# Token tiles loaded as whole rows in groups of four and turned on TensorE, with fewer issues a tile and the scatters spread over the steps

**Profile.** One profiled execution on the slowest core, in us unless ns is written; L12 is line 12 of the kernel. 1 busy time (PEld: TensorE's weight loads), 2 busy tenths in 40 slices (PEclk: granted clock), 3 DMA queues, 4 the chain that ended last, 5 costly groups with the idle time before them and its releaser, 6 DMA issues.

```text
span 457.2 us, 13776 instructions
## 1 busy us (share of the span) xinstructions
PE 360.8 (79%) x5363; PEld 179.0 (39%) x5363; DVE 244.4 (53%) x653; ACT 299.1 (65%) x524; POOL 222.7 (49%) x267
## 2 busy tenths in 40 slices
PE   5788999700999996967878679695895968969996
PEld 5456333200322453533434335252452525534424
DVE  8897867501248454832558316483164832739084
ACT  1366989600899995756757558476493865839882
POOL 8546517677000275455645547456275545736100
PEclk9789999955799997989989889799797988979999
DMA  6467996311024253444444534444444444453311
GB/s 149 98 175 203 204 296 172 103 52 36 2 76 107 36 114 85 93 109 90 114 93 100 115 77 110 92 101 103 89 103 102 94 114 99 86 125 84 99 45 48
DMA packets 78451, 47.92 MB, mean 105 GB/s; under 512 B 33724, under 2 KB 72828, under 8 KB 78369
## 3 DMA queue, kind: packets, MB, share of 16 engines
q1 hardware_dynamic: 70833, 41.68, 36.3%
q0 software_dynamic: 6640, 4.69, 7.3%
q10 hardware_dynamic: 912, 0.66, 0.7%
HBM read 34.17 MB, written 13.02 MB: 103 GB/s over the span
## 4 chain that ended last, share of the span: by engine, by line
SPq 29%; PE 28%; DVE 12%; issue 10%; POOL 7%; ACT 7%; DMA 6%; ACTq 0%; DVEq 0%; POOLq 0%
SPq L487 11%; PE ps L1395 10%; PE ps L1318 8%; POOL xslot_dram L653 7%; ACT probs L794 6%; DMA b_ring<-b_dram 3%; SPq L492 3%; DVE ps L969 3%; DVE xn_row L857 3%; PE ps L1342 3%; DMA k_aug<-far_dram 2%; SPq L405 2%; SPq L501 2%; SPq L497 2%; SPq L493 2%
## 5 line engine op out<-in xcount | busy, mean ns | idle before, releaser
L794 ACT ACTIVATE probs<-ps 128x512 f32<-128x512 f32 x384 | 203.6, 607 | 101.3 <-DVE ps L969 95.9
L1395 PE MATMUL ps<-q_aug,k_aug 128*32 128x512 bf16 x2048 | 169.8, 405 | 47.7 <-ACT probs L794 26.2
L1318 PE MATMUL ps<-probs,v_aug 128*32 128x512 f32 x1024 | 141.5, 630 | 0.7 <-ACT probs L794 0.7
L1395 PEld LDWEIGHTS ps<-q_aug,k_aug 128*32 128x32 bf16 x2048 | 52.7, 100 | 166.9 <-ACT probs L794 72.5
L969 DVE SCALAR_TENSOR_TENSOR ps<-ps,ndelta,toep 128x256 f32<-128x256 f32 (+2 forms) x160 | 74.6, 514 | 43.4 <-PE ps L1395 42.3
L969 DVE SCALAR_TENSOR_TENSOR ps<-ps,toep 128x384 f32<-128x384 f32 (+2 forms) x160 | 65.2, 453 | 49.8 <-PE ps L1395 48.8
L798 ACT ACTIVATE probs<-ps 128x1024 f32<-128x1024 f32 x64 | 63.6, 1026 | 25.8 <-PE ps L1395 25.7
L665 POOL DMA_INDIRECT sum_dram<-ytok,meta x39 | 61.9, 1586 | 36.8 <-DVE ytok L1109 27.1
L681 POOL TENSOR_TENSOR room<-room,gv_sb 128x256 f32<-128x256 f32 x39 | 28.8, 738 | 81.9 <-ACT room L802 81.9
L1356 PE MATMUL ps<-w_ring,hid 128*32 128x128 f32 x624 | 27.6, 301 | 34.3 <-DMA b_ring<-b_dram 34.2
L1342 PE MATMUL ps<-room,w_ring 128*32 128x128 f32 x1248 | 44.4, 287 | 0.0
(11 more groups left out here) (139 smaller groups left out, 239.5 us busy)
## 6 DMA issues: line engine op xcount, KB each, us to landing
w_ring<-in_w_t SPq DMA_DIRECT2D x39, 256.0 KB, 2.7
w_ring<-in_w_t SPq DMA_DIRECT2D x39, 128.0 KB
q_aug<-parts_dram SPq DMA_DIRECT2D x144, 32.0 KB
k_aug<-parts_dram SPq DMA_DIRECT2D x48, 96.0 KB
toep<-ext_dram SPq DMA_DIRECT2D x4, 768.0 KB, 4.0
parts_dram<-room SPq DMA_DIRECT2D x8, 384.0 KB, 3.2
xslot_dram<-free_row SPq DMA_DIRECT2D x1, 2535.0 KB, 15.1
room<-xslot_dram SPq DMA_DIRECT2D x156, 16.0 KB, 1.9
```

What stands on the lines that cost most here:

```text
L794: act.activation(p[:, j2 * CHUNK:(j2 + 1) * CHUNK], ps[:, 2 * (h % 2) + j2, :], ACT.Exp, scale=QSCALE).then_inc(probs_ready, 1)
L1318: last = mm(ps[32 * h:32 * h + VROW, PV_BANKS[c], :], v_aug[:, b * BLOCKS + j, at:at + VROW], probs[:, (g % 2) * HG + h, j2 * CHUNK:(j2 + ...
L1395: last = mm(ps[strip:strip + 32, 2 * (h % 2) + j2, :], k_aug[:, h, j * P + strip:j * P + strip + 32], q_aug[:, h, c * CHUNK:(c + 1) * CHUN ...
```

**Starting point.**

- time, median of 3 runs: 458.93 us
- the profiled execution: its time, its span: 459.01 us, 457.2 us
- TensorE busy: 360.8 us (79%)
- ScalarE busy: 299.1 us (65%)
- VectorE busy: 244.4 us (53%)
- GpSimd busy: 222.7 us (49%)
- chain that ended last: SyncE's queue, TensorE, VectorE: 29%, 28%, 12%
- of it L487 (token loads), L1395 (scores), L1318 (values): 11%, 10%, 8%
- 32 scatters (L653), mean of one on GpSimd: 966 ns
- TensorE busy and granted clock, 95 to 105 us: 0.00 us, 0.50
- 120 to 135 us: 14.55 us, 1.00
- 200 to 300 us: 78.99 us, 0.90
- 300 to 400 us: 82.36 us, 0.90

**Task.**

```python
xn = layernorm(x)                                    # x: (2, 1024, 128), float32
# attention
q, k, v = split(xn @ W_qkv + b_qkv)                  # 16 heads of 8
scores = q @ k.T / sqrt(8) + rel_bias[clip(i - j + 128, 0, 256)]
attn_out = softmax(scores) @ v @ W_out + b_out
# experts: top 2 of 8, weights by a softmax over the two
gout = xn @ Wg.T
topv, topi = top_k(gout, 2)
comb = one_hot(topi) weighted by softmax(topv)
h = silu(xn @ W1[e].T + b1[e]) * (xn @ W2[e].T + b2[e])     # 256 wide
moe_out = sum over e of comb[e] * (h @ W3[e].T + b3[e])
return x + attn_out + moe_out
```

**Change tried.** Tokens: instead of four loads a tile that turn 32-column strips on the way, and a load of the two meta columns, one DMA brings whole rows of four tiles; TensorE turns a tile by four strip products with the identity into PSUM, and VectorE copies it to xT instead of transposing it. Weights: one value load of the expert number a tile serves both weight loads, and w3 has a ring of eight. Biases: the three bf16 parts of b3 of all experts are loaded once, and a one-hot column per tile picks the row in expert_out. Scatters: they stand in the steps (0, 5) to (1, 5) among GpSimd's other work. Two pieces at the front change place: the far rows are filled by ScalarE, and the clearing of v_aug waits for the first normalised blocks.

```diff
+SCATTER = {(0, 5): (0, range(0, 6)), (0, 6): (0, range(6, 9)), (0, 7): (0, range(9, 12)), (1, 0): (0, range(12, 16)),
+           (1, 1): (1, range(0, 3)), (1, 2): (1, range(3, 6)), (1, 3): (1, range(6, 9)), (1, 4): (1, range(9, 12)),
+           (1, 5): (1, range(12, 16))}
-METAS = GROUPS
+GROUP = 4
+METAS = 3 * GROUP
+W3S = 2 * RING
...
+            sp.dma_start(b3_rows[0:PARTS * EXPERTS, :], b3_dram.rearrange("a e f -> (a e) f")).then_inc(ld_b3, 16)
...
-            def load_tokens(m, r):
-                rows = xslot_dram[ds(m * P, P), :]
-                if going(m, METAS):
-                    sp.wait_ge(summed, 16 * (m - METAS + 1))
-                sp.dma_start(meta[:, m % METAS, :], rows[:, D:XCOLS]).then_inc(tok_loaded[r], 16)
-                for b in range(P // 32):
-                    sp.dma_start(xtok[32 * b:32 * (b + 1), r, :].rearrange("j (a i) -> j a i", i=32),
-                                 rows[:, 32 * b:32 * (b + 1)].rearrange("(a j) i -> j a i", j=32)).then_inc(tok_loaded[r], 16)
+            def load_tokens(n):
+                tiles = range(n * GROUP, min((n + 1) * GROUP, ETILES))
+                rows, done = xslot_dram[tiles[0] * P:(tiles[-1] + 1) * P, :], tok_loaded[n % 2]
+                if n >= 2:
+                    sp.wait_ge(tile_turned, (n - 1) * GROUP)
+                if n >= METAS // GROUP:
+                    sp.wait_ge(summed, 16 * (tiles[0] - METAS + GROUP))
+                sp.dma_start(xrow[:, tiles[0] % METAS:tiles[0] % METAS + len(tiles), :],
+                             rows.rearrange("(t p) c -> p t c", p=P)).then_inc(done, 16)
             def load_weights(m, r):
                 e = sp.value_load(expert_i[0:1, ds(m, 1)], min_val=0, max_val=EXPERTS - 1)
                 sp.dma_start(w12_ring[:, r, :], w12_t[ds(e, 1), :, :].rearrange("e p f -> (e p) f")).then_inc(w12_loaded[r], 16)
-            def load_output_weights(m, r):
-                e = sp.value_load(expert_i[0:1, ds(m, 1)], min_val=0, max_val=EXPERTS - 1)
-                if going(m, RING):
-                    sp.wait_ge(y_done, m - RING + 1)
-                sp.dma_start(w3_ring[:, r, :, :], w3_t[:, ds(e, 1), :, :].rearrange("p e f d -> p (e f) d")).then_inc(w3_loaded[r], 16)
-                sp.dma_start(b3_ring[0:PARTS, r, :], b3_dram[:, ds(e, 1), :].rearrange("a e d -> a (e d)")).then_inc(w3_loaded[r], 16)
+                if going(m, W3S):
+                    sp.wait_ge(y_done, m - W3S + 1)
+                sp.dma_start(w3_ring[:, m % W3S, :, :], w3_t[:, ds(e, 1), :, :].rearrange("p e f d -> p (e f) d")).then_inc(w3_loaded[r], 16)
...
-            for k in range(TOPK):
-                if k == 1:
+            def scatter(k, tiles):
+                if k == 1 and 0 in tiles:
                     pool.wait_ge(scattered, 16 * TILES)
                     pool.tensor_copy(xn_row[:, :, D + 1], wtop[:, :, 1]).then_inc(weights_ready, 1)
                     pool.wait_ge(weights_ready, 2)
-                for t in range(TILES):
+                for t in tiles:
                     pool.indirect_dma_start(out=xslot_dram, out_offset=bass.IndirectOffsetOnAxis(ap=slot[:, k, t:t + 1], axis=0),
                                             in_=xn_row[:, t, :], in_offset=None).then_inc(scattered, 16)
...
                 if g == 6:
                     normalise(it, 0)
+                if (it, g) in SCATTER:
+                    scatter(*SCATTER[it, g])
...
-                dve.transpose(xT[:, buffer_of(g, 0, 2), :], xtok[:, r, :]).then_inc(tile_turned, 1)
+                dve.tensor_copy(xT[:, buffer_of(g, 0, 2), :], ps_xT).then_inc(tile_turned, 1)
...
+            def turn_tile(m):
+                n = m // GROUP
+                pe.wait_ge(tok_loaded[n % 2], 16 * (n // 2 + 1))
+                if going(m, 3):
+                    pe.wait_ge(y_saved, m - 2)
+                for strip in range(0, P, 32):
+                    last = mm(ps_xT[strip:strip + 32, :], xrow[:, m % METAS, strip:strip + 32], ident, start=True, stop=True,
+                              tile_position=(0, strip))
+                last.then_inc(turn_ready, 1)
...
-                    last = mm(ps_y[strip:strip + 32, :], twos[:, 0:32], b3_ring[:, r, :],
+                    last = mm(ps_y[strip:strip + 32, :], hot_cols[:, m - DRAIN, :], b3_rows[:],
...
                     if h == 0 and going(m, 2):
                         expert_out(m, g)
+                    if h == 0 and going(m, 0):
+                        turn_tile(m)
```

More of the change, by code:

```diff
@@ L174, in layer_kernel @@
         free_row = sb("free_row", [P, XCOLS])
-        meta = sb("meta", [P, METAS, 2])
+        xrow = sb("xrow", [P, METAS, XCOLS])
+        meta = xrow[:, :, D:XCOLS]
         wqkv_sb = sb("wqkv_sb", [P, 3 * D])
@@ L178, in layer_kernel @@
         w12_ring = sb("w12_ring", [P, RING, GV])
-        w3_ring = sb("w3_ring", [P, RING, FT, D])
-        b3_ring = sb("b3_ring", [P, RING, D], BF16)
+        w3_ring = sb("w3_ring", [P, W3S, FT, D])
+        b3_rows = sb("b3_rows", [P, D], BF16)
+        hot_cols = sb("hot_cols", [P, ETILES, 32], BF16)
+        own = sb("own", [P, EXPERTS])
         bqk_sb = sb("bqk_sb", [P, 2])
@@ L192, in layer_kernel @@
         ones = sb("ones", [P, P], BF16)
-        twos = sb("twos", [P, P], BF16)
         k_aug = sb("k_aug", [P, HG, SEQ], BF16)
@@ L237, in layer_kernel @@
         b3_p = sb("b3_p", [EXPERTS, PARTS, D], BF16)
-        diag = sb("diag", [EXPERTS, 2, EXPERTS])
-        range_e = sb("range_e", [EXPERTS, 2])
-        tile_hot = sb("tile_hot", [EXPERTS, 2, ETILES])
+        diag = sb("diag", [P, 2, EXPERTS])
+        range_e = sb("range_e", [P, 2])
+        tile_hot = sb("tile_hot", [P, 2, ETILES])
         absmax = sb("absmax", [P, 2, NCH])
@@ L254, in layer_kernel @@
         at = 2 * TOK
-        xtok = room[:, at:at + RING * D].rearrange("p (r d) -> p r d", r=RING)
-        at += RING * D
         xT = room[:, at:at + 2 * P].rearrange("p (r d) -> p r d", r=2)
@@ L259, in layer_kernel @@
         tanh_g = room[:, at:at + 2 * DFF].rearrange("p (r d) -> p r d", r=2)
-        at += 2 * DFF
-        gated = room[:, at:at + 2 * DFF].rearrange("p (r d) -> p r d", r=2)
+        gated = sb("gated", [P, 2, DFF])
         qk_r = probs[:, 0:2, :].rearrange("p n (s t) -> p n s t", s=2)
@@ L282, in layer_kernel @@
         PROJ_BANKS = 6, 5
-        ps_y, ps_b12 = ps[:, TILE_BANK, P:2 * P], ps[:, TILE_BANK, 0:GV // P * ETILES]
+        ps_xT, ps_y, ps_b12 = ps[:, TILE_BANK, 0:P], ps[:, TILE_BANK, P:2 * P], ps[:, TILE_BANK, 0:GV // P * ETILES]
         ld_x = [sem(f"ld_x{i}") for i in range(NCH)]
         ld_wqkv, ld_bqk, ld_bv, ld_bo, ld_rel = sem("ld_wqkv"), sem("ld_bqk"), sem("ld_bv"), sem("ld_bo"), sem("ld_rel")
-        ld_wg, ld_b123, ld_wo = sem("ld_wg"), sem("ld_b123"), sem("ld_wo")
+        ld_wg, ld_b3, ld_b123, ld_wo = sem("ld_wg"), sem("ld_b3"), sem("ld_b123"), sem("ld_wo")
         ld_toep, ld_toep_rest = sem("ld_toep"), sem("ld_toep_rest")
@@ L326, in layer_kernel @@
         pv_done, pv_saved, o_rcp_ready, o_normed = sem("pv_done"), sem("pv_saved"), sem("o_rcp_ready"), sem("o_normed")
-        tok_loaded = [sem(f"tok_loaded{i}") for i in range(RING)]
+        tok_loaded = [sem(f"tok_loaded{i}") for i in range(2)]
         w3_loaded = [sem(f"w3_loaded{i}") for i in range(RING)]
@@ L333, in layer_kernel @@
         y_done, y_saved = sem("y_done"), sem("y_saved")
-        ids_ready, weights_ready, sum_stored, summed = sem("ids_ready"), sem("weights_ready"), sem("sum_stored"), sem("summed")
+        turn_ready, ids_ready, weights_ready, sum_stored, summed = sem("turn_ready"), sem("ids_ready"), sem("weights_ready"), sem("sum_stored"), sem("summed")
         sum_loaded = [sem(f"sum_loaded{i}") for i in range(NCH)]
@@ L465, in _ @@
                 load_toep(hg * HG, (hg + 1) * HG, ld_toep_rest)
+            sp.wait_ge(b3_stored, 16)
+            sp.wait_ge(b3_clear, 1)
+            sp.dma_start(b3_rows[0:PARTS * EXPERTS, :], b3_dram.rearrange("a e f -> (a e) f")).then_inc(ld_b3, 16)
             def next_rows(it, g):
@@ L508, in step @@
                     sp.wait_ge(experts_ready, 1)
-                    sp.wait_ge(b3_stored, 16)
-                    sp.wait_ge(b3_clear, 1)
                     for r in range(RING - 1):
@@ L515, in step @@
                     sp.wait_ge(scattered, 16 * TOPK * TILES)
-                    for r in range(RING - 1):
-                        load_tokens(r, r)
+                    load_tokens(0)
+                if m >= 1 and m % GROUP == 1 and m // GROUP + 1 <= (ETILES - 1) // GROUP:
+                    load_tokens(m // GROUP + 1)
                 if going(m, 1 - RING):
[L519 to L523, removed]
+                    if m >= 0:
                         if going(m, 1):
@@ L527, in step @@
                         load_weights(m + RING - 1, buffer_of(g, 1 - RING, RING))
-                if going(m, -1):
-                    load_output_weights(m + 1, buffer_of(g, -1, RING))
                 if it < ITERS - 1:
```

(52 more changed lines are left out.)

**After the run.** Run time went down by 21.8%.

The kernel after takes 359.39 us, the median of 4 runs (357.99 to 359.47), against 459.24 us for the kernel before beside it: 0.7823 of the time, with a 95% interval of 0.7792 to 0.7854. The profiled execution took 357.99 us with a span of 356.2 us, 101.0 us shorter than the 457.2 us of before.

What follows compares the result with a forecast made beforehand. The prediction took VectorE's standstill behind GpSimd's scatters and SyncE's issue queue in the expert stage as the bounds: 459 - 26 - 65 = 368, plus 2 for new waits, gives 370 us, 8 times in 10 between 360 and 390.

Steps and rivals of the forecast that it cites:

- both main terms: VectorE's standstill behind GpSimd's scatters, 26 us saved, and SyncE's issue queue in the expert stage, 65 us saved.
- The direction: Whole kernel: faster by over 0.5% at 0.97, within 0.5% at 0.01, slower by over 0.5% at 0.02.
- the main cause: Expert stage: SyncE's issue queue sets the 6.99 us step; the change takes away more than 3 us of queue time.
- that term: Expert stage, 36 steps: from 6.99 to 5.2 us each, 187 us in all, 65 us less.
- my 0.1 to 0.2 us: Expert stage: time that the strip products and the copy out of PSUM add to a step.
- The occasional waits of TensorE: Expert stage: GpSimd, at some 4.4 us a step, adds occasional waits, allowed for within the 5.2 us step.
- the further 2 us that I set aside for new waits: Whole kernel: 2 us added to the sum of 368 us for new waits, giving 370 us.
- The standstill behind the scatters: VectorE waits 25.9 us for GpSimd, which issues 32 scatters in a row; spreading them saves 26 us almost whole.
- the work moved at the front changes 2 us at most: Front of the kernel: the moved work changes the time by 2 us at most; nothing entered the sum.
- The rival of the forecast: Expert stage: transfers set 6.99 us, and the TensorE-PSUM-VectorE path costs 0.8 us in 37 steps: 463 us; slower by over 0.5%: 0.02.

**Why the prediction was wrong, with both main terms right.**

**The direction and the main cause hold.** Most of the 101 us between the two profiled executions came from the expert stage, where the steps went at the pace of SyncE's queue of DMA issues: before, that queue waited only 3.0 us of 252, with about 6.9 us of work for a step of 6.99 us. The change took four turning token loads, the meta load, the bias load and one value load a tile out of it. That cut the work to about 3.3 us, and the 36 steps from expert tile 2 to the last, tile 38, went from 251.8 to 184.05 us, 67.7 us saved. With ten loads of 128 bytes a tile added to the queue and nothing else, a step took 5.95 us again and the kernel 403.31 us; with the old turned transfers added as dead traffic, 64 KB a tile in pieces of 128 bytes but in one issue, it took 356.21 us, no more than without. So the time of issuing held the steps, not the transfers. The added issues brought back only 30 us of the stage because they filled the queue to 5.9 us a step and not to 6.9.

**The size of that term.** The forecast had 5.2 us a step; it was 5.03 us undisturbed, against 4.81 us before, and 5.11 us on average. The new work is 0.22 us for the strip products, as the chain has them, just above my 0.1 to 0.2 us. The occasional waits of TensorE were fewer than allowed for: 36 steps of 5.03 us are 181.1 us, so they cost 3 us in all. GpSimd is the likely source, though no run tested it: it waited 28.6 us in 20 pieces for the DMA that adds the tile before to its tokens, and in two steps (near 201 and 206 us) expert_out began 0.1 and 0.5 us late on TensorE, the latter at 206.56 us, right after GpSimd had ended hid, which expert_out reads, at 206.46 us. That makes the term 67.7 instead of 65 us, and the further 2 us that I set aside for new waits were not needed: together a miss of 4.7 us, of which the longer stretch behind tile 38 and that from tile 0 to tile 2 take back 1.7 us.

**The standstill behind the scatters.** The forecast was that 26 us would go once GpSimd no longer issued 32 scatters in a row while VectorE waited for it. From the first group of eight exponents on ScalarE in the chain to the first expert tile, the kernel saved 26.9 us. With the scatters put back in one block VectorE waited 24.6 us once, tile 0 came 27.05 us later, and the kernel took 381.14 us (one run). So it was the block that cost the time, not the scatters as such.

**The step that failed: "the work moved at the front changes 2 us at most", which entered the sum as nothing.** The trace of after is 8.1 us shorter up to the eight exponents, and the moved pieces did it. GpSimd's six copies of the far rows and its clearing of v_aug ran beside VectorE's normalisation of the first eight blocks. That took 8.53 us before and 2.15 us after, with GpSimd waiting beside it. It stood in the chain of the kernel before; I took GpSimd's pieces for work of an engine off the path, without asking what they did to the engine beside them. With the whole front put back the normalisation took 8.40 us, tile 0 started 7.6 us later, and the kernel took 362.54 us. With the copies alone put back the normalisation took 3.25 us and the kernel 359.31 us. In the time of the whole kernel the runs bear out 3 to 5 us of the 8: 3.4 us by the ratios, 5.2 us between the profiled executions. Taken off 370 us, 3 to 8 us put the forecast at 362 to 367 us. The whole miss in the trace is 8.1 us here, 4.7 us in the expert stage and 0.9 us at the standstill, less the 1.7 us: 12.0 us, and 370 - 12.0 is the 358.0 us of the profiled execution.

Which of the two pieces costs VectorE how much, and why, stays open. One part is plain in the trace of the kernel before: the last of the eight normalisations starts at 15.17 us and takes 2.43 us, ending just after the clearing, which runs from 15.15 us for 2.37 us. The rest is not the clearing: in the same trace the second normalisation, at 9.33 us, takes 2.56 us and the third copy, at 10.25 us, 1.96 us. The copies took 5.82 us in the two traced executions in which VectorE began the normalisation first, and 2.75 us in the two in which GpSimd's copies began first. The edits differed as well (the clearing followed the copies at once in the slow pair and waited for the normalisation in the other), and no run parts the two. The Trainium skill, page "SBUF — State Buffer", section "Who interferes with whom", says that of a VectorE instruction in a two-port mode and a GpSimd instruction the one that issues first has the shared ports for its whole length, and the other waits. If the normalisation runs in such a mode, its last piece should wait for the clearing, and the trace agrees (2.43 us). Taking turns alone would give at most 2.15 + 2.75 + 2.37 = 7.3 us for the three pieces, an estimate from these rows; the measured 8.40 us is more, so there is something beside it.

**The rival of the forecast.** It said that the transfers and not their issue set the 6.99 us of a step, and that turning the tiles on TensorE by way of PSUM costs 0.8 us a step. It was wrong in both halves: dead transfers cost nothing, and the steps with the strip products are 0.22 us longer, not 0.8 us.

**What to carry to other kernels.**

Look at what the DMA queue waits for in the stage, not only at the engines: a queue that hardly waits at all can be what sets the pace, as here with 3.0 us of waits in 252, and fewer issues are then worth more than fewer bytes. When the instruction stream of an engine holds a run of slow issues, put it behind or between the work that others wait for. And give work "off the path" a price when it runs beside an engine that is on the path: compare that engine's duration per instruction with the same instruction elsewhere in the trace.

**What the runs showed of the hardware that I had not expected.**

- An issue on SyncE took, in the median, 0.25 us for a load of 128 bytes, 0.30 us for a q load of 32 KB, 0.33 to 0.37 us for a weight load of 128 or 256 KB, and 0.43 us for a turned token load, whether it had 16 KB in 128 pieces or 64 KB in 512. Single issues take far longer, and not of one kind alone: up to 1.88 us for a turned load in the kernel before, 1.95 us for a k load in the kernel after.
- TensorE's granted clock was lower where the engine had gaps. With ten small issues a tile it was 0.92 from 117 to 314 us, with the engine busy 172.99 of 197 us. Near the end of that kernel the engine was busy 1.07 us of 3.2 (341.0 to 344.2 us), and the clock was 0.53 in the next 2 us: 32 products that take 0.87 us in undisturbed steps took 1.92 us there, at 344.23 us. Without the gaps it stayed at 1.00 (2.4 GHz) with the engine busy 195.05 of 197 us. So the removal of waits also brought the full clock.
- GpSimd's six small copies took 5.82 or 2.75 us, and VectorE's eight instructions beside them 8.40 to 8.53 or 3.25 us; alone, VectorE took 2.15 us. In the slow pair of traces VectorE had begun first, in the other GpSimd.
